# Order of the first loads, stores, splits and score quads, and of one unit's loads against two key stores, in a gated cross-attention block

## The edit

It has five parts.

1. `QUADS`: the two short quads (0, 3) and (1, 3) come last; before, (0, 3) stood in the middle.
2. GpSimd splits the first queries before it makes the keys' part 2, where it did so after.
3. SP loads the context of sequence 1 after unit 0's negated rows have landed, where it did so right after the key stores. Two of the three DMAs of unit 0's negated rows go from ScalarE's queue to SP's, behind `load_unit(0, 1)` and a new wait for `neg_rows_ready`.
4. TensorE transposes unit 0's negated maxima ahead of the third group of values. ScalarE takes the gates' tanh after the query stores, where it did so ahead of them, and copies the third group of values after the negated rows.
5. `begin(3)`: `load_unit(1, 1)`, the sixth unit's loads, is issued ahead of `store_keys(2)` and `store_keys(3)`.

```diff
-QUADS = [(t, c) for t in range(QT) for c in range(CH)]
+QUADS = [(t, c) for t in range(QT) for c in range(CH - 1)] + [(t, CH - 1) for t in range(QT)]
...
-            sp.dma_start(ctx_in[:, 1, :], ctxT[1]).then_inc(ld_ctx[1], 16)
             sp.wait_ge(k_stored[0], 16 * PARTS)
             load_keys(0, 0)
             sp.wait_ge(q_stored, 16 * PARTS * PARTS)
             load_queries(0, 0)
             load_unit(0, 1)
+            sp.wait_ge(neg_rows_ready, 1)
+            for p in range(1, PARTS):
+                sp.dma_start(queries[0][NEG + p:NEG + p + 1, :, :], neg_rows[p * QH:(p + 1) * QH, :]).then_inc(neg_in, 16)
             sp.wait_ge(neg_in, 16 * PARTS)
+            sp.dma_start(ctx_in[:, 1, :], ctxT[1]).then_inc(ld_ctx[1], 16)
             load_unit(0, 2)
...
-                if u == 3:
-                    store_keys(2)
-                    store_keys(3)
                 if u >= 2 and u + 2 < B * NQ:
...
                     load_unit(b, q)
+                if u == 3:
+                    store_keys(2)
+                    store_keys(3)
...
+            pool.wait_ge(q_rows_ready, 1)
+            split(q_rows, [q_split[:, p, 0:S] for p in range(PARTS)], q_cut, 0).then_inc(q_cut, 1)
             for c in range(CH):
                 cols = slice(c * BANK, c * BANK + CW[c])
                 pool.wait_ge(k_mid, c + 1)
                 nc.gpsimd.tensor_tensor(split0[:, 2, cols], key_rest[:, cols], split0[:, 1, cols], ALU.subtract).then_inc(k_lo, 1)
-            pool.wait_ge(q_rows_ready, 1)
-            split(q_rows, [q_split[:, p, 0:S] for p in range(PARTS)], q_cut, 0).then_inc(q_cut, 1)
...
-            act.wait_ge(ld_gates, 16 * 2)
-            nc.scalar.activation(gate_t[:, :], gates[:, :], ACT.Tanh).then_inc(gate_step, 1)
             act.wait_ge(q_cut, 4)
...
-            first_values(2)
+            act.wait_ge(ld_gates, 16 * 2)
+            nc.scalar.activation(gate_t[:, :], gates[:, :], ACT.Tanh).then_inc(gate_step, 1)
             neg_copy(0, 0)
             act.wait_ge(neg_rows_ready, 1)
-            for p in range(PARTS):
-                act.dma_start(queries[0][NEG + p:NEG + p + 1, :, :], neg_rows[p * QH:(p + 1) * QH, :]).then_inc(neg_in, 16)
+            act.dma_start(queries[0][NEG:NEG + 1, :, :], neg_rows[0:QH, :]).then_inc(neg_in, 16)
+            first_values(2)
             first_values(3)
...
             count.then_inc(flag_sum, 1)
+            neg_transpose(0, 0)
             project_values(0, 2, value_banks[2]).then_inc(v_ready, 1)
-            neg_transpose(0, 0)
             project_values(0, 3, value_banks[3]).then_inc(v_ready, 1)
```

## The computation

```python
q = layernorm(x) @ W_Q ; k = ctx @ W_K ; v = ctx @ W_V          # 16 heads of 8
s = where(mask == 0, -1e9, q @ k.T / sqrt(8))                   # (4, 16, 256, 1601)
x = x + tanh(g_xattn) * (softmax(s) @ v) @ W_T
h = layernorm(x)
x = x + tanh(g_ffn) * sum over the top 2 experts of combine * (silu(h @ w1a) * (h @ w1b)) @ w2
```

## Baseline

| | us |
|---|---|
| median of 3 runs | 496.75 (495.82 to 498.2) |
| the profiled execution | 493.56 |
| its span | 491.8 |
| TensorE busy in the span | 451.4 |
| mean granted clock of TensorE | 0.969 of full |

### One profiled run, no edit

One profiled execution on the slowest core, in us unless ns is written; L12 is line 12 of the kernel. 1 busy time (PEld: TensorE's weight loads), 2 busy tenths in 40 slices (PEclk: granted clock), 3 DMA queues, 4 the chain that ended last, 5 costly groups with the idle time before them and its releaser, 6 DMA issues.

```text
span 491.8 us, 10098 instructions
## 1 busy us (share of the span) xinstructions
PE 451.4 (92%) x3864; PEld 264.6 (54%) x3866; DVE 353.9 (72%) x768; ACT 275.7 (56%) x569; POOL 85.9 (17%) x207
## 2 busy tenths in 40 slices
PE   7782999998967999999999999999999999999596
PEld 4321454644533555666655556566655466565386
DVE  4961787665644889887888897888888978533286
ACT  4201567675643766665666766566676666667121
POOL 4800506446910010000000100000001000000000
PEclk9986999999996999999999999999999999999799
DMA  7475447592371331211305221204042300000000
GB/s 264 117 181 123 88 127 152 158 275 89 102 181 26 83 67 23 58 33 28 63 0 110 52 40 44 47 5 84 3 103 39 59 2 1 3 1 2 21 1 11
DMA packets 20701, 35.23 MB, mean 72 GB/s; under 512 B 2236, under 2 KB 12924, under 8 KB 20524
## 3 DMA queue, kind: packets, MB, share of 16 engines
q1 hardware_dynamic: 19332, 33.96, 29.0%
q10 hardware_dynamic: 1320, 0.60, 0.6%
HBM read 26.49 MB, written 7.80 MB: 70 GB/s over the span
## 4 chain that ended last, share of the span: by engine, by line
PE 72%; DVE 12%; POOL 5%; DMA 4%; issue 3%; ACT 3%; SPq 1%; ACTq 0%; POOLq 0%; DVEq 0%
PE banks L1046 18%; PE banks L1012 17%; PE banks L994 14%; PE banks L1070 10%; PE banks L1078 5%; DVE chunk_max L748 3%; DVE chunk_max L730 3%; DMA queries<-q_parts 2%; PE banks L895 2%; DMA queries<-neg_rows 1%; POOL new_rows L478 1%; PE banks L901 1%; ACT probs L624 1%; DMA xs<-x 1%; DVE late L832 1%
## 5 line engine op out<-in xcount | busy, mean ns | idle before, releaser
L748 DVE TENSOR_REDUCE chunk_max<-banks 128x1 f32<-128x512 f32 (+1 forms) x390 | 240.3, 663 | 62.7 <-PE banks L994 61.5
L624 ACT ACTIVATE probs<-banks 128x512 f32<-128x512 f32 x384 | 212.6, 600 | 109.2 <-PE banks L1012 108.9
L1012 PE MATMUL banks<-queries,keys 75*128 75x256 bf16 (+1 forms) x832 | 158.6, 276 | 9.7 <-DMA queries<-neg_rows 9.3
L994 PE MATMUL banks<-keys,queries 72*128 72x512 bf16 x480 | 146.5, 338 | 8.4 <-DMA queries<-q_parts 6.9
L1012 PEld LDWEIGHTS banks<-queries,keys 75*128 75x128 bf16 (+1 forms) x832 | 72.5, 101 | 87.5 <-issue 31.0
L1046 PE MATMUL banks<-probs,value_t 128*9 128x256 f32 x1536 | 101.8, 383 | 1.5 <-ACT probs L624 1.5
L1070 PE MATMUL banks<-late,w 128*128 128x256 f32 x256 | 67.5, 392 | 0.0
L1046 PEld LDWEIGHTS banks<-probs,value_t 128*9 128x9 f32 x1536 | 32.8, 90 | 47.3 <-issue 17.6
L994 PEld LDWEIGHTS banks<-keys,queries 72*128 72x128 bf16 x480 | 42.5, 97 | 24.2 <-DMA queries<-q_parts 7.2
L1070 PEld LDWEIGHTS banks<-late,w 128*128 128x128 f32 x256 | 47.1, 194 | 10.9 <-issue 5.2
L832 DVE SCALAR_TENSOR_TENSOR late<-late,banks 128x256 f32<-128x256 f32 x64 | 26.8, 419 | 35.6 <-ACT late L646 34.0
(11 more groups left out here) (116 smaller groups left out, 260.2 us busy)
## 6 DMA issues: line engine op xcount, KB each, us to landing
keys<-k_parts SPq DMA_DIRECT2D x48, 300.2 KB
k_parts<-split SPq DMA_DIRECT2D x6, 400.2 KB, 5.0
ctx_in<-ctxT SPq DMA_DIRECT2D x3, 800.5 KB, 8.1
k_parts<-late SPq DMA_DIRECT2D x6, 400.2 KB, 5.7
queries<-q_parts SPq DMA_DIRECT2D x16, 144.0 KB
w<-w1T SPq DMA_DIRECT2D x1, 2048.0 KB, 12.6
q_parts<-q_split SPq DMA_DIRECT2D x9, 192.0 KB, 2.6
w<-mask SPq DMA_DIRECT2D x2, 800.5 KB, 6.7
```

Of the source, the lines that this page charges most:

```text
L624: nc.scalar.activation(probs[:, s % (2 * QH), :], ring[ring_bank["scores", n]][:, :], ACT.Exp, scale=SCALE).then_inc(probs_ready, 1)
L748: nc.vector.reduce_max(dst, src, axis=AX.X).then_inc(chunk_used, 1)
L994: last = nc.tensor.matmul(dst[:, i * CW[c]:(i + 1) * CW[c]], queries[q][0:ROWS, j, t * P:(t + 1) * P], keys[q][0:ROWS, j, c * BANK:c * BAN ...
L1012: last = nc.tensor.matmul(dst, keys[q][0:KR, j, t * P:t * P + w], queries[q][0:KR, j, :], start=True, stop=not with_mask)
```

## Expected

TensorE was taken as the bound, busy for 451.4 of 491.8 us, so only its waits could go: 10.4 us at unit 5 plus 2.3 at the start, 12.7 off 493.56, gives 480.9 (484.0 from the median); range 479.0 to 489.0.

## Measured

The edit saved 3.1% of the run time.

The changed kernel took 485.55 us in the median of its four runs beside the result (479.82 to 495.93), against 497.37 before. The ratio is 0.969, with a 95% interval of 0.961 to 0.977, from the undisturbed runs. Its profiled execution took 479.82 us against 493.56 for the one of before: 13.7 us less, where the sum of the prediction had 12.7. Each of the two is near the fast end of its kernel's executions.

The account below looks back on a forecast made before the run.

Parts of the forecast that it names:

- the sum of the prediction: Whole kernel: 10.4 us at unit 5 plus 2.3 us at the start, 12.7 us off the profiled 493.56.
- Part 5, 10.4 us forecast: Unit 5's start: the 6.9 us wait goes whole, plus 3.5 us from 7.0 us at the 1.2 GHz level.
- a choice between 8.9 and 11: Unit 5's saving: 8.9 us if another engine limits the stretch, 11.0 if the wind-up on both sides goes too.
- The start, 2.3 us forecast: Ahead of attention: last key store lands at 28.3, 16.5 us more of loads, so attention at 44.8 instead of 47.09.
- the residue of 0.6: Loads before attention: an estimated 0.6 us for the last 100 KB or so of query stores sharing the engines.
- 33.7 as their latest landing: Query stores before attention: issue ends at 26.6, landing 7.1 us later, so at the latest at 33.7.
- Part 1 and part 4, forecast as hidden: Start: negated rows out near 34.6 instead of 38.13, worth nothing behind loads until 44, 3.5 us without that cover.
- Part 3's cost: Sequence 1's context: issued about 44.7, landed at 52.9, first used at 55.9; 3 us of slack, cost nothing.
- The idle quarter of the DMA engines: Rival at the start: two queued units run at up to 207 GB/s, attention at 40.9, 479.5 to 480.1 us; chance 0.14.
- the second rival: Start gains nothing: last key store lands after 7.1 us, or query stores compete longer; 486.4 to 489.3 us; chance 0.22.
- No store of sequence 3 was late: Rival before unit 6's loads: sequence 3's stores land too late, 33 us after issue giving 498.7 us; chance 0.02.
- Forecast from the median, 484.0: Whole kernel: the same forecast taken from the median of the runs shown, 496.75 us, instead of the profiled 493.56.

Follow-up runs that it names:

- the query split first: The kernel before with only GpSimd's split of the first queries moved ahead of the keys' part 2; ratio 0.999 (0.994 to 1.003).
- the context late: The kernel before with only the context of sequence 1 (800 KB) loaded after unit 0's negated rows have landed; ratio 0.996 (0.991 to 1.001).
- parts 1 to 4 alone: The changed kernel with unit 5's loads put back behind the stores of sequences 2 and 3; ratio 0.988 (0.981 to 0.995) to the kernel before.
- part 5 alone: The kernel before with only unit 5's loads put ahead of the stores of sequences 2 and 3; median 487.71 us against 499.68, ratio 0.975.
- part 2 undone: The changed kernel with GpSimd making the keys' part 2 first again, then splitting the first queries; ratio 0.968 (0.963 to 0.974).
- the third unit: The changed kernel with unit 3's loads (1044 KB) queued ahead of unit 1's; profiled execution 486.72 us, ratio 0.981 (0.972 to 0.989).
- quads and transposes alone: The kernel before with short quads last, transposes ahead of the third group of values, tanh and one copy moved on ScalarE; ratio 0.998.
- the negated rows on ScalarE's queue in the changed kernel: The changed kernel with all three transfers of unit 0's negated rows on ScalarE's queue and SP's new wait gone; median 485.52 us.
- 28: The changed kernel with 28 unread matmuls of 512 columns while TensorE waits for the start of attention; ratio 0.981 (0.974 to 0.988).
- the two kernels with 12: The changed kernel with 12 unread matmuls ahead of attention, median 482.87 us; and that with unit 2's negated rows ahead of sequence 3's context, 483.04.

## Review

### Why the prediction was right

**Part 5, 10.4 us forecast.** Behind the start of attention the span fell by 10.3 us. Unit 5's loads were issued at 119.3, which is 122.8 less the earlier start, and TensorE ran through at full clock where it had stood and then crept. The part alone gave 10.7 by its trace. That the low clock behind the wait would be saved whole was a choice between 8.9 and 11, and it held, although VectorE had left no slack in that stretch by the estimate. Nothing came late in its place: the stores of sequence 2 moved by 1.8 us against the rest, not 3.2, as the three key loads in front were issued in 1.29 us instead of 2.75; the stores of sequence 3 went out at 132.0, and the next loads, at 145.3, had no wait. The agreement also needed a draw: behind the start of attention the low clock held 4.2 us of busy TensorE in the profiled execution of before and 4.1 in the one of after. With the 19.6 us that it held in the execution with the query split first, the same comparison would have been off by half the difference, almost 8 us.

**The start, 2.3 us forecast, 3.5 measured.** The mechanism was right and two terms were mis-sized; next to part 5's 10.4 that hardly shows in the sum. The last key store ended its computation at 23.7 as forecast and landed at 27.56, 3.9 us behind its issue instead of 4.8; that is 0.7 us. From there to attention were 16.0 us instead of 16.5, at 160 GB/s and a share of 0.80: the residue of 0.6 did not exist, as the query stores had landed when unit 0's queries were issued at 28.83. I had set 33.7 as their latest landing, from the 7.1 us that they took before. The run with the context late shows what that 7.1 was made of: without the 800 KB they landed 2.6 us sooner. I had taken this landing time over from a queue that the change itself emptied. The residue is not always nothing, though. SP's queue with parts 1 to 4 alone, whose start is the same program:

```profile
27.41 1.25 SPq L325 DMA_DIRECT2D keys<-k_parts  x3
32.27 0.29 SPq L330 DMA_DIRECT2D queries<-q_parts  x1
```

Here the stores had landed only at 32.3, and from 27.41 to attention at 43.93 were 16.5 us, the forecast's own figure. So 0.5 of the 1.2 us by which the forecast was short differs from execution to execution.

**Part 1 and part 4, forecast as hidden.** The negated rows were copied at 34.17 (forecast: out near 34.6), the reductions ran 13.82 us without a gap, and alone the two parts gave nothing that can be measured. The cover is unit 1's loads.

**Part 2** was written as the cause of an earlier query store and of a later key store, with a net gain inside the sum. Alone and undone it can't be measured in the time, and undone it moves the start by 0.4 us. Most of the 3.5 us comes from the 800 KB that part 3 took out of the stretch (2.8 alone).

**Part 3's cost.** The context was issued at 43.32, and its first use, at 54.67, had no wait: 11.1 us after the start of attention, as in the earlier trace rows. SP's new wait for the negated rows was forecast to find them ready; in fact SP had issued unit 1's loads at 31.0 and stood until 34.55. It held nothing, as nothing else was to be issued.

**The rivals.** The idle quarter of the DMA engines did not fill: 0.80 and 0.81 with two and three units queued. By the Trainium skill (page DMA: Bandwidth & Descriptors, section on why a DMA increments its semaphore by 16) a transfer of 24 partitions uses 12 of the 16 engines at most, a share of 0.75. The traces agree in that a deeper queue adds nothing, but lie 0.05 and 0.06 above it, and what makes these up no row shows. The start did gain: the last key store landed after 3.9 us, not after the second rival's 7.1. No store of sequence 3 was late. Forecast from the median, 484.0, the measured 485.55 is within the spread of its own runs.

### What to carry to other kernels

Here a wait of TensorE cost its own length and half of what ran behind it at the lower clock (6.9 + 3.4 us at unit 5), and the second term is a draw: read the clock behind the wait in several executions. A landing time read from a trace belongs to the queue in front of it; when a change takes bytes out of that queue, the landing time has to be worked out anew. A small transfer that is needed soon does not belong behind a large one that nobody needs yet: the negated rows of unit 2 stood behind 800 KB, were just in time in ten executions, and cost 1.6 to 2.6 us in the three in which these 800 KB were slow. That the other order removes this is argued, not shown.

### What the runs showed of the hardware that was not expected

**The clock can come back late although TensorE is busy throughout, and not always equally late.** In the windows shown above, TensorE was busy for all of 15.5 us (query split first) and 10.0 us (part 5 alone) at the 1.2 GHz level; in the changed kernel it was back at 2.4 GHz after 4.1 us, in the same part of the program. All of them had stood idle for 8 to 11 us. Summed like this over the eleven profiled executions without added matmuls, the low clock behind the start held 4.0 to 5.8 us of busy TensorE in eight, and 10.5 (part 5 alone), 19.6 (query split first) and 19.8 (part 2 undone) in three. The length of the idle time does not order them: it was 15.1 us with the third unit, which came back after 4.0, and 8.9 us with part 2 undone. Much of the scatter of the runs goes with this: over the 62 runs of the kernel before, the time at the lower level, estimated from granted clock and span as 2 x (1 - clock) x span, goes from 30.5 to 56.2 us, and the time rises by 0.37 us with each (correlation 0.88). The changed kernel has one such place less. What decides how long it lasts was not tried.

**A 2 KB transfer on another queue can be held by the loads as well.** On ScalarE's queue the last of the negated rows landed at most 2.9 us after its issue (36.4 to 39.3, quads and transposes alone) when unit 1's loads were issued only at 36.7 to 38.6, and 7.0 us after it (37.1 to 44.1, the negated rows on ScalarE's queue in the changed kernel) when two units' loads were already under way: these had landed when TensorE ran on, at 44.3.

**TensorE stood 2.9 to 3.5 us ahead of the added matmuls** (3.50 with 28, 3.36 and 2.92 in the two kernels with 12, all "issue"). In this gap lie the read of the mask's flag, the branch on it, and the wait for ScalarE's copy of the last values, which ended at 36.56, 36.61 and 36.72; the 2.8, 2.0 and 2.2 us behind that copy nothing in the traces accounts for. That it is the branch is not shown: with the quads and transposes alone, 3.36 us of "issue" stand between two matmuls of one slot (the row at 43.02), where there is no branch. The loads hide it here.
